# Audio tower: the routing weights' transpose moved to VectorE, a third buffer for sig and scaled, and the x3 banks turned by one

## The chip, the cores and the metric

The kernel runs on one core of a Trainium2 chip. The metric is the device time of one execution in microseconds. In the text PE is TensorE, DVE is VectorE, ACT is ScalarE, POOL is GpSimd and SP is the engine whose queue issues every DMA here.

## What is computed

128 sequences of 64 steps are turned into path signatures of depth 4 and projected to 128 features per step, which gives 128 x 63 = 8064 tokens. Two residual blocks follow: an attention within each sequence, and a feed-forward part with one shared expert and 64 routed ones, of which each token takes six. Most of the time goes into the second of them:

```python
scores = xf @ w_gate.T
top_vals, top_idx = jax.lax.top_k(scores, TOP_K)
expert_weights = jax.nn.softmax(top_vals, axis=-1)
comb = jnp.zeros(scores.shape, xf.dtype).at[jnp.arange(T)[:, None], top_idx].set(expert_weights)
x1 = jax.nn.silu(jnp.einsum('td,eid->tei', xf, w1))
x3 = jnp.einsum('td,eid->tei', xf, w3)
y = jnp.einsum('tei,eid->ted', x1 * x3, w2)
routed = jnp.einsum('ted,te->td', y, comb)
shared = jax.nn.silu(xf @ w_sg.T) * (xf @ w_su.T) @ w_sd.T
return (routed + shared).reshape(orig_shape)
```

Every expert is computed for every token, and comb, which is zero for the experts not chosen, scales the hidden values.

## The kernel before

**Two phases.** The first (to about 473 us) computes signatures and their projection, 63 steps in a row. The second has 16 groups of tokens, the first 384 columns wide, the others 512. The change touches the second.

**A group** is a loop over NQ = 34 pairs q of hidden blocks of 128 rows: q = 0 and 1 are the shared expert, each later q holds two routed experts. PE computes for pair q the gate product x1 (`x1_hi`, `x1_lo`: L1193, L1194, L1203), the up product x3 (`x3_hi`, `x3_lo`: L1199, L1200, L1207), and the down product of pair q - 4 (`down`: L1232, L1233, L1235). Each product is three matmuls, since operands are split into a high and a low part. The low part of x (x_lo) is needed by the third one only. For q = 0 PE runs x1_hi, x3_hi, x1_lo, x3_lo in this order, for the others x1 whole and then x3 whole.

**What follows PE on a pair**, each on its own queue, in program order:

- ACT: `silu` (L678) reads x1's bank and writes `sig[q % 2]`; `high_part` (L684), here hi(q), rounds the product into hid_hi. The order on ACT is silu(q), hi(q - 1), silu(q + 1), hi(q), and so on (HI_LAG = 1).
- POOL: `scale` (L537) multiplies sig by the routing weights in cbb into `scaled[q % 2]`, for q of 2 and more.
- DVE: `hidden` (L983) multiplies x3's bank by scaled (by sig for q < 2) in place; `low_part` (L989), here low(q), subtracts hid_hi from it. low(q - 1) comes after hidden(q) (LO_LAG = 1).

silu(q) waits for x1, and for the last reader of its sig buffer. scale(q) waits for silu(q), for cbb and for hidden(q - 2). x3_hi(q) waits for low of the last pair in the same x3 bank (`X3_SLOT`, L1292), x1_hi(q) for silu(q - 2). Eight PSUM banks are in use: two for x1, four for x3, one for y and one, `pa`, for the attention.

**The attention and routing of the next group** are spread over pairs 7 to 30 of the present one, by the table `RUN` (L1310): at a pair q the step is issued behind the work of that pair. On DVE, at the pairs of `AHEAD`, the order inside a pair is another: at q = 25, where `comb` stands, low(24), the comb steps (L954 to L960, the last writes `comb`, 126 tokens x 4 x 64 experts), then hidden(25).

**The routing weights' way.** At q = 28 PE transposes comb by two matmuls into pa (L1179), ACT copies pa to combT (L646), SP stores combT by two DMAs (L393, `store_comb`) to the DRAM array routing_weights (experts x tokens). SP then loads from it, spread over 64 partitions, the weights of four pairs at a time into one of two cbb buffers: eight batches a group, two DMAs each (L406, `load_batch`). Batch k serves pairs 4k + 2 to 4k + 5, and waits for the last reader of its buffer. SP's order at a group's end is: batch 7, store_comb of the next group, batches 0, 1 and 2 of the next group, the out stores of the group (L371), the h2c loads (L382). Batch 0 also waits for the stores to have landed. At k = 5 SP stores h2 and loads h_tok (L376, L366).

**The turn between two groups.** ACT writes the new x_hi (`x_high`, L668) at q = 33, ahead of silu(33), once the last x3 product of the group is out. DVE writes x_lo (`x_low`, L969) behind hidden(32), that is ahead of low(31). DVE transposes the finished y in 32x32 blocks (L996) at q = 2 of the next group.

Of the kernel before, what the change touches and what calls it, by code (L numbers as in the profile page):

```python
# [28 lines left out]
P = 128  # L29
# [4 lines left out]
NE = 64  # L34
# [55 lines left out]
def audio_tower(nc, x, tgrid, wt, bias, wq, wk, wvt, wgt, ffw, out):  # L90
    h_dram = nc.dram_tensor("h_tokens", (NB, T, D), F32).ap()
    comb_dram = nc.dram_tensor("routing_weights", (NE, NTOK), F32).ap()
    comb_store = comb_dram.rearrange("e (g a h t) -> g h e a t", g=NG, h=2, t=TT)
# [17 lines left out]
    with ExitStack() as ctx:  # L111
# [54 lines left out]
        sig = sb("sig", [P, 2, CW])  # L166
        scaled = sb("scaled", [P, 2, CW])
# [32 lines left out]
        hid_lo = sb("hid_lo", [P, HID_SLOTS, CW], F32R)  # L200
        rep = sb("rep", [P, 2, BATCH, P])
# [62 lines left out]
        s_tail = sem("s_tail")  # L264
        s_xr = sem("s_xr")
# [14 lines left out]
        def last_use(slots, g, q):  # L280

            d = 1
            while slots[(q - d) % NQ] != slots[q]:
                d += 1
            return g * NQ + q - d + 1

        def wait_apart(eng, s, value, place):


            eng.wait_ge(s, value)  # L290
            nc.vector.memset(spare[:, place:place + 1], 0.0)

# [4 lines left out]
        def _(sp):  # L297
# [52 lines left out]
            def load_rows(rows):  # L350

                sp.wait_ge(s_zero, 4)
# [89 lines left out]
        def _(pool):  # L442
# [74 lines left out]
            pool.wait_ge(s_zero, 4)  # L517
# [54 lines left out]
        def _(act):  # L572
# [47 lines left out]
            def act_step(g, name):  # L620
                if name == "xnT":
                    act.wait_ge(s_pe, g * 8 + 1)
                    nc.scalar.activation(xnT[:].rearrange("p a b -> p (a b)"), pa[:], ACT.Copy).then_inc(s_ac, 1)
                if name == "pT":
                    act.wait_ge(s_pe, g * 8 + 2)
                    nc.scalar.activation(pT[:].rearrange("p a b -> p (a b)"), pa[:], ACT.Copy).then_inc(s_ac, 1)
                if name == "exp":
                    for b in range(2):
                        act.wait_ge(s_dv, g * N_DV + DV["sub"] - 1 + b)
                        v = att[b * TP:(b + 1) * TP, :, b * TP:b * TP + T]  # L630
                        nc.scalar.activation(v, v, ACT.Exp).then_inc(s_ac, 1)
                if name == "x2T":
                    act.wait_ge(s_pe, g * 8 + 6)
                    compact(x2n[:], pa[:]).then_inc(s_ac, 1)
                if name == "score":
                    act.wait_ge(s_pe, g * 8 + 7)
                    nc.scalar.activation(score[0:TT, :, 0:NE],
                                         pa[0:TT, 0:PT * NE].rearrange("p (a e) -> p a e", a=PT),
                                         ACT.Copy).then_inc(s_ac, 1)
                if name == "gexp":  # L640
                    act.wait_ge(s_dv, g * N_DV + DV["gsub"])
                    nc.scalar.activation(pa[0:TT, PT * NE:2 * PT * NE], pa[0:TT, 0:PT * NE], ACT.Exp).then_inc(s_ac, 1)
                if name == "combT":
                    act.wait_ge(s_pe, g * 8 + 8)
                    after(act, s_comb, 32 * g)
                    nc.scalar.activation(combT[:].rearrange("p a t -> p (a t)"), pa[:, 0:GT // 2], ACT.Copy).then_inc(s_ac, 1)  # L646
# [6 lines left out]
            def append(g):  # L653

                act.wait_ge(s_ac, g * 8 + AC["x2T"])
                after(act, s_tail, g)
                nc.scalar.activation(xr[:, bass.ds(HEADROOM - g * GB, GT)], x2n[:], ACT.Copy).then_inc(s_xr, 1)

            def x_high(g):
                w = width(g)  # L660
                if isinstance(g, int) and g == 0:
                    act.wait_ge(s_ac, AC["x2T"])
# [25 lines left out]
            def pairs(g, qs, attention=False, prev=True):  # L688
                for q in qs:
# [7 lines left out]
                    if attention:  # L697
                        if q == RUN["tail"]:
                            tail(g + 1)
                        for name in NAMES:  # L700
                            if q == RUN[name]:
# [31 lines left out]
        def _(dve):  # L733
# [129 lines left out]
            dve.wait_ge(s_zero, 4)  # L863
# [19 lines left out]
            def dve_step(g, name):  # L883
# [10 lines left out]
                if name == "sub":  # L894

                    dve.wait_ge(s_pe, g * 8 + 3)
# [35 lines left out]
                if name == "top":  # L932
                    wait_apart(dve, s_ac, g * 8 + AC["score"], 2)
# [16 lines left out]
                if name == "comb":  # L950
                    dve.wait_ge(s_dv, base + DV["taken"])
                    dve.wait_ge(s_ac, g * 8 + AC["gexp"])
# [8 lines left out]
                                            ALU.mult).then_inc(s_dv, 1)  # L961

# [9 lines left out]
            def hidden(g, q):  # L972
# [70 lines left out]
        def _(pe):  # L1043
# [102 lines left out]
            def pe_step(g, name):  # L1146
                base = g * N_DV
                if name == "pe_xnT":
                    after(pe, s_ac, g * 8)
                    transpose_group(xn, pa, g, DV["xn1"]).then_inc(s_pe, 1)  # L1150
                if name == "pe_pT":
                    pe.wait_ge(s_ac, g * 8 + AC["xnT"])
                    nc.tensor.matmul(pa[:], qk_sb[:], xnT[:].rearrange("p a b -> p (a b)"), start=True,
                                     stop=True).then_inc(s_pe, 1)
                if name == "pe_score":
                    pe.wait_ge(s_ac, g * 8 + AC["pT"])
# [13 lines left out]
                if name == "pe_gate":  # L1170
                    pe.wait_ge(s_ac, g * 8 + AC["x2T"])
# [65 lines left out]
            def pairs(g, qs, attention=False, prev=True):  # L1237
                for q in qs:
# [29 lines left out]
            pe.wait_ge(s_ac, AC["combT"])  # L1268
# [33 lines left out]
for _name, _ops in (("var1", 8), ("xn1", 4), ("sub", 4), ("v", 4), ("h2", 1), ("var2", 8), ("xn2", 4),  # L1302
# [5 lines left out]
AC = {"xnT": 1, "pT": 2, "exp": 4, "x2T": 5, "score": 6, "gexp": 7, "combT": 8}  # L1308
# [4 lines left out]
       "taken": 24, "gexp": 24, "comb": 25, "pe_combT": 28, "combT": 28}  # L1313
# [31 lines left out]
```

## Time and profile before

| what | value |
|---|---|
| median of 3 runs | 1705.86 us (1705.62 to 1705.94) |
| the profiled execution | 1705.21 us, its span 1703.4 us |
| PE busy | 1670.7 us (98%), 7957 matmuls |
| DVE busy | 1292.6 us (76%) |
| ACT busy | 829.1 us (49%) |
| POOL busy | 989.5 us (58%) |
| chain that ended last | PE 92%, DVE 3%, issue 2%, POOL 1%, ACT 1%, DMA 1% |
| PE clock granted | 0.998 of full speed |
| DMA | 164.70 MB, 97 GB/s over the span |

Busy is the time in which an engine executes. Matmuls overlap in the records, so PE's progress is read from the distance between starts, not from durations. Waits are listed by the instruction that waited and what released it. The releaser is inferred: it is the last of the possible ones by the profile. A pair and an instruction are matched by counting L983, L989 and L1193 from x_high, which stands at q = 33.

### The profile page before, as it was taken

How to read it: one execution, taken by the hardware profiler on the slowest of the kernel's cores; microseconds unless marked ns; L12 is line 12 of the kernel's file. 1: busy time of each engine (PE TensorE's matmuls, PEld its weight loads, DVE VectorE, ACT ScalarE, POOL GpSimd, SP SyncE). 2: the span in 40 equal slices, each digit the busy share in tenths (PEclk: the TensorE clock that was granted, in tenths of full speed). 3: DMA queues.
4: the chain of work that ended last, by engine and by line, in shares of the span. 5: the costliest groups of instructions: out<-in, count | busy, mean ns of one | idle time of the engine just before them, and what ended most of it. 6: DMA issues, size and time to landing. Idle time of an engine off the chain costs nothing.

```text
span 1703.4 us, 30675 instructions
## 1 busy us (share of the span) xinstructions
PE 1670.7 (98%) x7957; PEld 1369.3 (80%) x7957; DVE 1292.6 (76%) x2997; ACT 829.1 (49%) x1477; POOL 989.5 (58%) x1126
## 2 busy tenths in 40 slices
PE   5999999999999999999999999999999999999998
PEld 4888888888878888888878788888878788888886
DVE  8888888888757777777777777777777777777765
ACT  2111111111136566666666666666656666665654
POOL 5666666665415555565555556566555556556555
PEclk9999999999999999999999999999999999999999
DMA  3001001100024555555564655565555555565463
GB/s 98 28 29 29 29 29 29 29 20 10 16 49 113 130 126 114 135 133 120 119 138 114 135 128 119 116 148 114 128 122 129 119 138 123 119 131 132 113 137 81
DMA packets 170270, 164.70 MB, mean 97 GB/s; under 512 B 77604, under 2 KB 106012, under 8 KB 170240
## 3 DMA queue, kind: packets, MB, share of 16 engines
q1 hardware_dynamic: 170240, 164.35, 42.2%
q8 instruction: 13, 0.21, 0.1%
q14 instruction: 17, 0.14, 0.0%
HBM read 149.82 MB, written 14.45 MB: 96 GB/s over the span
## 4 chain that ended last, share of the span: by engine, by line
PE 92%; DVE 3%; issue 2%; POOL 1%; ACT 1%; DMA 1%; POOLq 0%; SPq 0%; DVEq 0%; ACTq 0%
PE x_ps L1199 7%; PE x_ps L1193 7%; PE x_ps L1203 7%; PE x_ps L1207 7%; PE x_ps L1200 7%; PE x_ps L1194 7%; PE u_ps L1046 7%; PE u_ps L1048 7%; PE u_ps L1047 7%; PE y_ps L1235 6%; PE y_ps L1232 6%; PE y_ps L1233 6%; PE u_ps L1068 3%; PE ta_ps L1055 2%; PE pa L1132 2%
## 5 line engine op out<-in xcount | busy, mean ns | idle before, releaser
L537 POOL TENSOR_TENSOR scaled<-sig,cbb 128x512 f32<-128x512 f32 (+1 forms) x512 | 648.5, 1274 | 490.2 <-ACT sig L678 441.5
L983 DVE TENSOR_TENSOR x_ps<-x_ps,scaled 128x512 f32<-128x512 f32 (+1 forms) x512 | 350.8, 688 | 269.2 <-POOL scaled L537 266.3
L684 ACT ACTIVATE hid_hi<-x_ps 128x512 fp32r<-128x512 f32 (+1 forms) x544 | 322.3, 592 | 244.5 <-DVE x_ps L983 240.8
L678 ACT ACTIVATE sig<-x_ps 128x512 f32<-128x512 f32 (+1 forms) x544 | 322.2, 592 | 191.5 <-PE x_ps L1203 152.5
L989 DVE TENSOR_TENSOR hid_lo<-x_ps,hid_hi 128x512 fp32r<-128x512 f32 (+1 forms) x544 | 365.0, 671 | 27.1 <-ACT hid_hi L684 25.4
L1193 PE MATMUL x_ps<-x_hi,w_hi 128*128 128x512 f32 (+1 forms) x544 | 226.2, 416 | 0.6 <-ACT sig L678 0.5
L583 ACT ACTIVATE at_hi<-ta_ps 128x512 fp32r<-128x512 f32 x63 | 37.7, 598 | 375.9 <-PE t_ps L1057 375.9
L1199 PE MATMUL x_ps<-x_hi,w_hi 128*128 128x512 f32 (+1 forms) x544 | 213.6, 393 | 3.9 <-DVE hid_lo L989 3.8
L1235 PE MATMUL y_ps<-hid_lo,w_hi 128*128 128x512 f32 (+1 forms) x544 | 210.5, 387 | 0.3 <-DVE hid_lo L989 0.3
L1203 PE MATMUL x_ps<-x_lo,w_hi 128*128 128x512 f32 (+1 forms) x544 | 210.6, 387 | 0.0
L1194 PE MATMUL x_ps<-x_hi,w_lo 128*128 128x512 f32 (+1 forms) x544 | 210.4, 387 | 0.0
L1232 PE MATMUL y_ps<-hid_hi,w_hi 128*128 128x512 f32 (+1 forms) x544 | 210.3, 386 | 0.0
L1207 PE MATMUL x_ps<-x_lo,w_hi 128*128 128x512 f32 (+1 forms) x544 | 210.2, 386 | 0.0
L1200 PE MATMUL x_ps<-x_hi,w_lo 128*128 128x512 f32 (+1 forms) x544 | 210.0, 386 | 0.0
L1233 PE MATMUL y_ps<-hid_hi,w_lo 128*128 128x512 f32 (+1 forms) x544 | 209.8, 386 | 0.0
L1046 PE MATMUL u_ps<-ws_hi,at_hi 128*128 128x512 f32 x504 | 204.1, 405 | 5.9 <-DVE ws_lo L773 4.2
L822 DVE SCALAR_TENSOR_TENSOR h_sb<-u_ps,slot,h_sb 128x128 f32<-128x128 f32 x504 | 176.3, 350 | 31.3 <-PE u_ps L1068 15.4
L1048 PE MATMUL u_ps<-ws_lo,at_hi 128*128 128x512 f32 x504 | 197.9, 393 | 0.0
L1047 PE MATMUL u_ps<-ws_hi,at_lo 128*128 128x512 f32 x504 | 197.4, 392 | 0.0
L1199 PEld LDWEIGHTS x_ps<-x_hi,w_hi 128*128 128x128 f32 x544 | 102.0, 188 | 35.9 <-DVE hid_lo L989 16.5
L1193 PEld LDWEIGHTS x_ps<-x_hi,w_hi 128*128 128x128 f32 x544 | 102.4, 188 | 21.8 <-ACT sig L678 4.4
L1235 PEld LDWEIGHTS y_ps<-hid_lo,w_hi 128*128 128x128 f32 x544 | 102.1, 188 | 21.4 <-DVE hid_lo L989 1.1
(148 smaller groups left out, 2415.9 us busy)
## 6 DMA issues: line engine op xcount, KB each, us to landing
cbb<-routing_weights SPq DMA_DIRECT2D x240, 512.0 KB, 6.1
chunk<-ffw SPq DMA_DIRECT2D x16, 408.0 KB, 3.2
cbb<-routing_weights SPq DMA_DIRECT2D x14, 384.0 KB, 5.0
h_tokens<-h_sb SPq DMA_DIRECT2D x63, 64.0 KB, 1.5
h_attended<-h SPq DMA_DIRECT2D x32, 126.0 KB
h2c<-h_attended SPq DMA_DIRECT2D x60, 64.0 KB, 2.3
out<-y_sb SPq DMA_DIRECT2D x60, 64.0 KB, 3.6
h_tok<-h_tokens SPq DMA_DIRECT2D x30, 126.0 KB
```

The source lines that it names most:

```text
L537: nc.gpsimd.tensor_tensor(scaled[:, q % 2, 0:w], sig[:, q % 2, 0:w], cbb[:, k % 2, (q - 2) % BATCH, 0:w], ALU.mult).then_inc(s_sc, 1)
L684: nc.scalar.activation(hid_hi[:, k, 0:width(g)], x3_ps[:, X3_SLOT[q], 0:width(g)], ACT.Copy).then_inc(s_hi, 1)
L983: nc.vector.tensor_tensor(hid, hid, factor, ALU.mult).then_inc(s_h, 1)
L989: nc.vector.tensor_tensor(hid_lo[:, k, 0:w], x3_ps[:, X3_SLOT[q], 0:w], hid_hi[:, k, 0:w].bitcast(F32), ALU.subtract).then_inc(s_lo, 1)
L1046: nc.tensor.matmul(o, lhs_hi, rhs_hi, start=first, stop=False)
L1193: nc.tensor.matmul(o, w(0, q, w_hi), x_hi[:, 0:width(g)], start=True, stop=False)
L1194: nc.tensor.matmul(o, w(0, q, w_lo), x_hi[:, 0:width(g)], start=False, stop=False)
L1199: nc.tensor.matmul(o, w(1, q, w_hi), x_hi[:, 0:width(g)], start=True, stop=False)
L1200: nc.tensor.matmul(o, w(1, q, w_lo), x_hi[:, 0:width(g)], start=False, stop=False)
L1203: nc.tensor.matmul(x1_ps[:, q % 2, 0:width(g)], w(0, q, w_hi), x_lo[:, 0:width(g)], start=False, stop=True).then_inc(s_x1, 1)
L1207: nc.tensor.matmul(x3_ps[:, X3_SLOT[q], 0:width(g)], w(1, q, w_hi), x_lo[:, 0:width(g)], start=False, stop=True).then_inc(s_x3, 1)
L1235: nc.tensor.matmul(o, w(2, q, w_hi), hid_lo[:, k, 0:width(g)], start=False, stop=q == NQ - 1).then_inc(s_y, 1)
```

## The change

- From the second group on, comb is no longer transposed by PE and copied by ACT. DVE transposes it in 32x32 blocks into a new buffer combB (128 x 256) right behind the comb steps, at q = 25. comb gets a memset at the start, as its last two partitions are now read.
- SP stores combB by eight DMAs of 32 partitions x 4 x 32 (or 30) columns in place of two of 64 partitions x 2 x 126. A run in DRAM is 128 bytes (120) in place of 504.
- The first group keeps the old way. The semaphore counts are split in two for that (`pe_at`, `ac_at`).
- sig and scaled get three buffers in place of two, chosen by SIG_SLOT.
- X3_SLOT: pairs 0 to 5 stay on banks 0, 1, 2, 0, 1, 2. From pair 6 on the turn of four begins at bank 0 in place of bank 3.

```diff
         cbb = sb("cbb", [P, 2, BATCH, CW])
-        sig = sb("sig", [P, 2, CW])
-        scaled = sb("scaled", [P, 2, CW])
+        sig = sb("sig", [P, SIG_SLOTS, CW])
+        scaled = sb("scaled", [P, SIG_SLOTS, CW])
...
+        combB = sb("combB", [P, PT * NE])
...
             def store_comb(g):
-                sp.wait_ge(s_ac, g * 8 + AC["combT"])
-                for h in range(2):
-                    sp.dma_start(comb_store[g, h], combT[h * NE:(h + 1) * NE, :, :]).then_inc(s_comb, 16)
+                if isinstance(g, int) and g == 0:
+                    sp.wait_ge(s_ac, AC0["combT"])
+                    for h in range(2):
+                        sp.dma_start(comb_store[g, h], combT[h * NE:(h + 1) * NE, :, :]).then_inc(s_comb, 16)
+                    return
+                sp.wait_ge(s_cb, g)
+                for i in range(P // BK):
+                    nt = min(BK, TT - i * BK)
+                    for c in range(NE // BK):
+                        rows = comb_rows[g, c * BK:(c + 1) * BK, :, i * BK:i * BK + nt]
+                        cols = combB[i * BK:(i + 1) * BK, :].rearrange("p (a c t) -> p a c t", a=PT, c=NE // BK)
+                        sp.dma_start(rows, cols[:, :, c, 0:nt]).then_inc(s_comb, 16)
...
                 if k == 0:
-                    sp.wait_ge(s_comb, (g + 1) * 32)
+                    sp.wait_ge(s_comb, g * 128 + 32)
...
+            nc.gpsimd.memset(comb[:], 0.0).then_inc(s_zero, 1)
...
-                after(pool, s_h, n - 1)
+                after(pool, s_h, last_use(SIG_SLOT, g, q))
                 w = width(g)
-                nc.gpsimd.tensor_tensor(scaled[:, q % 2, 0:w], sig[:, q % 2, 0:w], cbb[:, k % 2, (q - 2) % BATCH, 0:w],
+                j = SIG_SLOT[q]
+                nc.gpsimd.tensor_tensor(scaled[:, j, 0:w], sig[:, j, 0:w], cbb[:, k % 2, (q - 2) % BATCH, 0:w],
                                         ALU.mult).then_inc(s_sc, 1)
...
-                if q in (2, 3):
-                    after(act, s_h, n - 1)
+                u = q - last_gap(SIG_SLOT, q)
+                if 0 <= u < 2:
+                    after(act, s_h, g * NQ + u + 1)
                 else:
-                    after(act, s_sc, g * (NQ - 2) + q - (1 if q < 2 else 3))
-                nc.scalar.activation(sig[:, q % 2, 0:width(g)], x1_ps[:, q % 2, 0:width(g)], ACT.Silu).then_inc(s_silu, 1)
+                    after(act, s_sc, g * (NQ - 2) + (u - 1 if u > 0 else u + 1))
+                nc.scalar.activation(sig[:, SIG_SLOT[q], 0:width(g)], x1_ps[:, q % 2, 0:width(g)], ACT.Silu).then_inc(s_silu, 1)
...
+                    if not first:
+                        dve.wait_ge(s_dv, base + k)
+                        dve.wait_ge(s_comb, g * 128 - 96)
+                        nc.vector.transpose(combB[:], comb[:].rearrange("p a e -> p (a e)")).then_inc(s_cb, 1)
...
-X3_SLOT = [0, 1, 2, 0, 1, 2] + [(q + 3) % X3_SLOTS for q in range(NQ - 6)]
-
+X3_SLOT = [0, 1, 2, 0, 1, 2] + [q % X3_SLOTS for q in range(NQ - 6)]
+
+SIG_SLOTS = 3
+SIG_SLOT = [0, 1, 0, 1] + [q % SIG_SLOTS for q in range(NQ - 4)]
...
-       "taken": 24, "gexp": 24, "comb": 25, "pe_combT": 28, "combT": 28}
+       "taken": 24, "gexp": 24, "comb": 25}
```

## Rows read from the trace of the kernel before

**Rows 1.** Windows, one group: length; PE, PEld, DVE, ACT, POOL busy; PEclk; DMA; GB/s

```profile
701.76:777.72 75.96, 75.72 (x359) 61.65 (x358) 57.01 (x127) 47.56 (x84) 44.64 (x38) 1.00 0.55 125
```

**Rows 2.** Waits of PE's weight loads from 560 us on: total, times, longest

```profile
PEld x_ps L1199 <- DVE hid_lo L989: 15.9, 29, 0.9
```

**Rows 3.** Timeline (start, us, instruction): x3_hi(7), x3_hi(8), low(5)

```profile
728.01 0.39 PE L1199 MATMUL x_ps<-x_hi,w_hi 128*128 128x512 f32 x1
...
730.05 0.39 PE L1199 MATMUL x_ps<-x_hi,w_hi 128*128 128x512 f32 x1
...
729.00 0.68 DVE L989 TENSOR_TENSOR hid_lo<-x_ps,hid_hi 128x512 fp32r<-128x512 f32 x1
```

**Rows 4.** Timeline, PE at the turn between two groups

```profile
713.13 0.39 PE L1194 MATMUL x_ps<-x_hi,w_lo 128*128 128x512 f32 x1
713.76 0.50 PE L1199 MATMUL x_ps<-x_hi,w_hi 128*128 128x512 f32 x1 [0.24 <-DVE hid_lo L989]
714.10 0.39 PE L1200 MATMUL x_ps<-x_hi,w_lo 128*128 128x512 f32 x1
...
715.63 0.50 PE L1199 MATMUL x_ps<-x_hi,w_hi 128*128 128x512 f32 x1
...
717.12 0.39 PE L1193 MATMUL x_ps<-x_hi,w_hi 128*128 128x512 f32 x1
```

**Rows 5.** Timeline, DVE at the same turn: x_low, low(31), low(32)

```profile
712.41 0.69 DVE L969 TENSOR_TENSOR x_lo<-xr,x_hi 128x512 fp32r<-128x512 f32 x1
713.02 0.68 DVE L989 TENSOR_TENSOR hid_lo<-x_ps,hid_hi 128x512 fp32r<-128x512 f32 x1
...
714.89 0.68 DVE L989 TENSOR_TENSOR hid_lo<-x_ps,hid_hi 128x512 fp32r<-128x512 f32 x1
```

**Rows 6.** Timeline, ScalarE at the same turn: x_high

```profile
711.75 0.63 ACT L668 ACTIVATE x_hi<-xr 128x512 fp32r<-128x512 f32 x1
```

**Rows 7.** Timeline, PE at the comb transposes, and x1_hi(30)

```profile
701.76 0.38 PE L1179 MATMUL pa<-ident,comb 126*128 126x126 f32 x2
...
704.06 0.39 PE L1193 MATMUL x_ps<-x_hi,w_hi 128*128 128x512 f32 x1
```

**Rows 8.** Source view of L996: durations min/median/max in ns

```profile
L996 DVE STREAM_TRANSPOSE yb<-y_ps x16: 573/716/717, 569.6 to 1697.5; 128x512 f32<-128x512 f32 x15, 128x384 f32<-128x384 f32 x1
```

**Rows 9.** Timeline: comb, hidden(25) and (26), low(26); silu(27); x3_hi(30)

```profile
699.42 0.42 DVE L960 TENSOR_TENSOR comb<-pa,grs 126x256 f32<-126x256 f32 x1
699.77 1.29 DVE L983 TENSOR_TENSOR x_ps<-x_ps,scaled 128x512 f32<-128x512 f32 x2
...
703.59 0.68 DVE L989 TENSOR_TENSOR hid_lo<-x_ps,hid_hi 128x512 fp32r<-128x512 f32 x1
...
700.98 0.59 ACT L678 ACTIVATE sig<-x_ps 128x512 f32<-128x512 f32 x1
...
704.75 0.39 PE L1199 MATMUL x_ps<-x_hi,w_hi 128*128 128x512 f32 x1
```

**Rows 10.** Source views L406 (batch 5, then batch 7) and L371: landing times

```profile
DMA to landing us min/median/max: 5.1/5.9/6.7
...
L406 SPq DMA_DIRECT2D cbb<-routing_weights x2: 599/599/599, 698.7 to 699.5; - x2
...
DMA to landing us min/median/max: 5.2/5.9/6.7
...
DMA to landing us min/median/max: 3.3/3.5/3.7
```

**Rows 11.** Timeline: scale(29) and (30), scale(2); SP's loads, batch 0 first

```profile
705.15 2.56 POOL L537 TENSOR_TENSOR scaled<-sig,cbb 128x512 f32<-128x512 f32 x2 [0.96 <-ACT sig L678]
...
718.85 1.28 POOL L537 TENSOR_TENSOR scaled<-sig,cbb 128x512 f32<-128x512 f32 x1 [4.59 <-ACT sig L678]
...
707.99 19.73 SPq L406 DMA_DIRECT2D cbb<-routing_weights  x6
```

**Rows 12.** Waits over the whole span, ScalarE's silu for GpSimd

```profile
ACT sig L678 <- POOL scaled L537: 37.0, 56, 0.9
```

More of the change, by code:

```diff
@@ L92, in audio_tower @@
     comb_dram = nc.dram_tensor("routing_weights", (NE, NTOK), F32).ap()
+    comb_rows = comb_dram.rearrange("e (g a t) -> g e a t", g=NG, t=TT)
     comb_store = comb_dram.rearrange("e (g a h t) -> g h e a t", g=NG, h=2, t=TT)
@@ L264, in audio_tower @@
         s_tail = sem("s_tail")
+        s_cb = sem("s_cb")
         s_xr = sem("s_xr")
@@ L278, in after, with last_gap @@
                 eng.wait_ge(s, value)
-        def last_use(slots, g, q):
+        def last_gap(slots, q):
             d = 1
@@ L284, in last_use @@
                 d += 1
-            return g * NQ + q - d + 1
+            return d
+        def last_use(slots, g, q):
+            return g * NQ + q - last_gap(slots, q) + 1
         def wait_apart(eng, s, value, place):
@@ L291, in wait_apart, with pe_at, ac_at @@
             nc.vector.memset(spare[:, place:place + 1], 0.0)
+        def pe_at(g, name):
+            return PE0[name] if isinstance(g, int) and g == 0 else (g - 1) * N_PE + PE0["combT"] + PE1[name]
+        def ac_at(g, name):
+            return AC0[name] if isinstance(g, int) and g == 0 else (g - 1) * N_AC + AC0["combT"] + AC1[name]
         block = ctx.enter_context(nc.Block())
@@ L350, in load_rows @@
             def load_rows(rows):
-                sp.wait_ge(s_zero, 4)
+                sp.wait_ge(s_zero, 5)
                 for j in range(RING):
@@ L516, in _ @@
                                   ident[:, 0:GB].rearrange("p (a b) -> p a b", b=2)).then_inc(s_sel, 1)
-            pool.wait_ge(s_zero, 4)
+            pool.wait_ge(s_zero, 5)
             pool.wait_ge(s_ready, 1)
@@ L621, in act_step @@
                 if name == "xnT":
-                    act.wait_ge(s_pe, g * 8 + 1)
+                    act.wait_ge(s_pe, pe_at(g, "xnT"))
                     nc.scalar.activation(xnT[:].rearrange("p a b -> p (a b)"), pa[:], ACT.Copy).then_inc(s_ac, 1)
                 if name == "pT":
-                    act.wait_ge(s_pe, g * 8 + 2)
+                    act.wait_ge(s_pe, pe_at(g, "pT"))
                     nc.scalar.activation(pT[:].rearrange("p a b -> p (a b)"), pa[:], ACT.Copy).then_inc(s_ac, 1)
@@ L632, in act_step @@
                 if name == "x2T":
-                    act.wait_ge(s_pe, g * 8 + 6)
+                    act.wait_ge(s_pe, pe_at(g, "x2T"))
                     compact(x2n[:], pa[:]).then_inc(s_ac, 1)
                 if name == "score":
-                    act.wait_ge(s_pe, g * 8 + 7)
+                    act.wait_ge(s_pe, pe_at(g, "gate"))
                     nc.scalar.activation(score[0:TT, :, 0:NE],
@@ L643, in act_step @@
                 if name == "combT":
-                    act.wait_ge(s_pe, g * 8 + 8)
-                    after(act, s_comb, 32 * g)
+                    act.wait_ge(s_pe, pe_at(g, "combT"))
                     nc.scalar.activation(combT[:].rearrange("p a t -> p (a t)"), pa[:, 0:GT // 2], ACT.Copy).then_inc(s_ac, 1)
@@ L653, in append @@
             def append(g):
-                act.wait_ge(s_ac, g * 8 + AC["x2T"])
+                act.wait_ge(s_ac, ac_at(g, "x2T"))
                 after(act, s_tail, g)
@@ L661, in x_high @@
                 if isinstance(g, int) and g == 0:
-                    act.wait_ge(s_ac, AC["x2T"])
+                    act.wait_ge(s_ac, AC0["x2T"])
                     src = x2n[:, 0:w]
@@ L700, in pairs @@
                         for name in NAMES:
-                            if q == RUN[name]:
+                            if q == RUN.get(name):
                                 act_step(g + 1, name)
@@ L862, in _ @@
             dve.wait_ge(s_ready, 1)
-            dve.wait_ge(s_zero, 4)
+            dve.wait_ge(s_zero, 5)
             def ts(o, i, a, b, op0, op1):
@@ L894, in dve_step @@
                 if name == "sub":
-                    dve.wait_ge(s_pe, g * 8 + 3)
+                    dve.wait_ge(s_pe, pe_at(g, "score"))
                     for b in range(2):
@@ L909, in dve_step @@
                     for b in range(2):
-                        dve.wait_ge(s_ac, g * 8 + AC["exp"] - 1 + b)
+                        dve.wait_ge(s_ac, ac_at(g, "exp") - 1 + b)
                         r = slice(b * TP, (b + 1) * TP)
@@ L920, in dve_step @@
                 if name == "h2":
-                    dve.wait_ge(s_pe, g * 8 + 5)
+                    dve.wait_ge(s_pe, pe_at(g, "out"))
                     if first:
@@ L932, in dve_step @@
                 if name == "top":
-                    wait_apart(dve, s_ac, g * 8 + AC["score"], 2)
+                    wait_apart(dve, s_ac, ac_at(g, "score"), 2)
                     for p in range(PT):
@@ L951, in dve_step @@
                     dve.wait_ge(s_dv, base + DV["taken"])
-                    dve.wait_ge(s_ac, g * 8 + AC["gexp"])
+                    dve.wait_ge(s_ac, ac_at(g, "gexp"))
                     k = DV["comb"]
@@ L977, in hidden @@
                     dve.wait_ge(s_silu, n + 1)
-                    factor = sig[:, q % 2, 0:width(g)]
+                    factor = sig[:, SIG_SLOT[q], 0:width(g)]
                 else:
                     dve.wait_ge(s_sc, g * (NQ - 2) + q - 1)
-                    factor = scaled[:, q % 2, 0:width(g)]
+                    factor = scaled[:, SIG_SLOT[q], 0:width(g)]
                 hid = x3_ps[:, X3_SLOT[q], 0:width(g)]
@@ L1148, in pe_step @@
                 if name == "pe_xnT":
-                    after(pe, s_ac, g * 8)
                     transpose_group(xn, pa, g, DV["xn1"]).then_inc(s_pe, 1)
                 if name == "pe_pT":
-                    pe.wait_ge(s_ac, g * 8 + AC["xnT"])
+                    pe.wait_ge(s_ac, ac_at(g, "xnT"))
                     nc.tensor.matmul(pa[:], qk_sb[:], xnT[:].rearrange("p a b -> p (a b)"), start=True,
@@ L1155, in pe_step @@
                 if name == "pe_score":
-                    pe.wait_ge(s_ac, g * 8 + AC["pT"])
+                    pe.wait_ge(s_ac, ac_at(g, "pT"))
                     for p in range(PT):
@@ L1170, in pe_step @@
                 if name == "pe_gate":
-                    pe.wait_ge(s_ac, g * 8 + AC["x2T"])
+                    pe.wait_ge(s_ac, ac_at(g, "x2T"))
                     for p in range(PT):
@@ L1247, in pairs @@
                         for name in NAMES:
-                            if q == RUN[name]:
+                            if q == RUN.get(name):
                                 pe_step(g + 1, name)
@@ L1267, in _ @@
             pairs(0, range(EARLY, EARLY + 1), prev=False)
-            pe.wait_ge(s_ac, AC["combT"])
+            pe.wait_ge(s_ac, AC0["combT"])
             pe.wait_ge(s_kept0, 3)
@@ L1306 @@
 N_DV = _n
-AC = {"xnT": 1, "pT": 2, "exp": 4, "x2T": 5, "score": 6, "gexp": 7, "combT": 8}
+AC0 = {"xnT": 1, "pT": 2, "exp": 4, "x2T": 5, "score": 6, "gexp": 7, "combT": 8}
+AC1 = {"xnT": 1, "pT": 2, "exp": 4, "x2T": 5, "score": 6, "gexp": 7}
+N_AC = 7
+PE0 = {"xnT": 1, "pT": 2, "score": 3, "v": 4, "out": 5, "x2T": 6, "gate": 7, "combT": 8}
+PE1 = {"xnT": 1, "pT": 2, "score": 3, "v": 4, "out": 5, "x2T": 6, "gate": 7}
+N_PE = 7
 RUN = {"tail": 8, "append": 30, "var1": 7, "rstd1": 8, "xn1": 9, "pe_xnT": 11, "xnT": 11, "pe_pT": 12, "pT": 12,
```

2 lines of the change are left out of this document (1 added, 1 removed).

## Prediction

> **What bounds the kernel now.** I read the stage window first: in the 75.96 us that one group of 512 token columns takes, PE is busy for 75.72 us and DVE for 57.01 us [rows 1]. Then the ends of PE's idle time. After the first group PE's weight loads wait 29 times for L989 (hid_lo), 15.9 us in all, and each time it is the first matmul of an x3 pair, L1199 [rows 2]. The timeline shows where these waits lie. In the middle of a group a pair takes nine matmuls in 2.04 us (728.01 to 730.05 [rows 3]), 0.227 us a step. At the turn from one group to the next, the 14 steps from 713.13 to 717.12 last 3.99 us instead of 14 x 0.227 = 3.17: **0.82 us are lost at the turn** [rows 4]. Elsewhere in a group of 512 columns I found no step that waits for data: what a group takes over 34 x 2.04 us is the attention and routing matmuls. So the time is PE's instruction count plus this one stall, and a gain on any other engine counts only where it releases PE.
>
> **Where the stall comes from.** x3_hi(q) waits until L989 has read the bank's last user. Before the change pair 0 takes the bank of pair 31 and pair 1 that of pair 32, three pairs back. DVE's low part of pair 31 stands in its queue behind x_low (712.41), which waits for the new x_hi (ScalarE 711.75), so it ends at 713.02 + 0.68 = 713.70, and PE starts at 713.76. The low part of pair 32 ends at 714.89 + 0.68 = 715.57, and PE starts at 715.63 [rows 4 to 6].
>
> **Part 1, X3_SLOT.** Pairs 0, 1 and 2 now take the banks of pairs 30, 31 and 32, four back. x3_hi(0) then needs pair 30's low part, done before x_low starts. x3_hi(1) needs pair 31's, 713.70, and comes up on PE after 715.0. Late next would be x_lo (ready at 712.41 + 0.69 = 713.10, wanted four matmuls after the group's first, near 713.8) and x_hi (ready at 712.38, wanted near 712.9): both in time [rows 5, 6]. So I take the whole 0.82 us. The three-bank stretch is not gone: it moves from pairs 0 to 5 to pairs 3 to 8. Newly exposed are pairs 6, 7 and 8. The tightest is x3_hi(8) at 730.05, which now needs pair 5's low part, done at 729.00 + 0.68 = 729.68: 0.3 us to spare after the usual 0.06 for the signal [rows 3]. There DVE is paced by PE itself, so the distance should hold. Gain 0.82 us a turn, 15 turns: 12.3 us.
>
> **Part 2, the transpose leaves PE and ScalarE.** From the two comb transposes at 701.76 to x1_hi(30) at 704.06 PE takes 2.30 us for what is otherwise 2.04: they cost 0.26 us a group [rows 7]. ScalarE loses combT, which stands beside PE's work and releases nothing that is late: for it I count nothing.
>
> **Part 3, the transpose on DVE.** No 128x256 block transpose is in the trace. The 32x32 transpose of yb takes 573 ns for 384 columns and 716 ns for 512 [rows 8], so 1.12 ns a column and 144 ns fixed: 430 ns for 256. It waits for comb's own result. comb starts at 699.42 and takes 0.42, and today hidden(25) starts at 699.77, before comb has drained [rows 9]. With the transpose, start 699.87, end 700.30: hidden(25) at 700.22 to 700.30, **0.45 to 0.53 us later**. Bounds: nothing (if DVE had slack), and 0.79 us (if it took as long as the 512-column one).
>
> What is queued behind it: hidden(25), hidden(26), low(25), and through them ScalarE's hi(25) and silu(27), GpSimd's scale(27) and so on. And DVE has no slack here: both products run back to back behind the routing steps. silu(27) ran from 700.98 for 0.59, to 701.57 [rows 9]. x1_hi(29) needs it, and without the comb transposes PE reaches x1_hi(29) at 701.76. The margin of 0.19 is less than the delay. With 0.49 of delay silu(27) ends at 702.06, PE starts at 702.11, and its second matmul comes 0.34 after instead of 0.227, as behind the stall at 713.76 to 714.10 [rows 4]. PE loses 0.35 + 0.11 = 0.46 us where it had gained 0.26: **net +0.20**, and with some slower steps after a restart I take +0.24. x3_hi(30), at 704.75 today, needs low(26), which ends at 703.59 + 0.68 = 704.27 and then at 704.76. PE comes there near 704.9, so that wait is just covered [rows 9]. The delay of 0.24 us that x_hi inherits at the turn is what PE inherits too, so the margins of part 1 stand. In the first, 384-column group the result is about the same.
>
> The Trainium skill (VectorE: DVE Perf Modes, "The three transpose paths") puts a 128x128 bf16 transpose at 390 ns on TensorE and 311 ns on VectorE, which speaks for the move. By that difference, as an estimate, two such tiles would be 0.16 us a group cheaper. By the rows the move is a loss, because what counts is where DVE's queue stands, not the two durations.
>
> **Part 4, eight stores for two.** SP has issued batch 7's two loads (698.7 and 699.5, 0.8 us apart) before them, and the stores become ready near 700.3, three pairs earlier than behind combT. Eight issues, at most 0.8 us apart as the loads are, end by 707. Runs of 128 bytes land later than long ones: the out stores, 64 KB in such runs, take 3.3 to 3.7 us [rows 10]. So the routing weights are in memory by 710.5 at the latest, and the next group's batch 0 loads, at 707.99 today, start between 707 and 710.5. These are two loads 0.8 us apart, each landing after up to 6.7 us, so the second is in between 714.5 and 718.0. scale(2), at 718.85 today and 0.6 earlier then, waits for it [rows 10, 11]. At the middle (708.7) there are 2 us to spare. I cost it at nothing. If that cover were gone, what is missing would go on to hidden(2), low(1) behind it, and x3_hi(4), which waits for low(1).
>
> **Part 5, three buffers for sig and scaled.** ScalarE is labelled as waiting 37.0 us for POOL's scaled [rows 12], which looks like what a third buffer removes. But ScalarE's queue is silu(q), hi(q-1), silu(q+1). hi(q-2) stands ahead of silu(q) and itself waits for hidden(q-2), hence for scale(q-2), which is what silu(q) waited for. scale(q) follows silu(q), so its wait for hidden(q-2) was met as well. The waits that are loosened never ended last. Cost and gain: 0. The one memset of comb joins GpSimd's five before the first group, a stretch in which PE still works on the last tokens of the first phase: 0 too, and a few tenths of a microsecond once if it is not covered.
>
> **The sum.** Per group -0.82 + 0.24 = -0.58 us, rounded down to -0.56 for the two odd ends; x 15 = **-8.4 us**. The profiled execution took 1705.21 us (its span of 1703.4 and 1.8 around it), so 1696.8. The median of the runs shown lies 0.65 above that execution: **1697.5**.
>
> **The rivals.**
> (a) Both gains: DVE takes the transpose up and PE does not see it. -0.82 - 0.26 = -1.08 a group, -16 us, 1689.7. For it: DVE has 19 us idle in a group [rows 1]. Against it: the 0.19 us margin at silu(27). Chance 0.13.
> (b) The third buffer pays: the 37.0 us of label are real, and the loop over ScalarE, GpSimd and DVE tightens, so that silu(27)'s lateness is taken up. It ends where (a) does, 1690. Against it: the program order in part 5. Chance 0.05.
> (c) The three-bank stretch only moves its stall, to pairs 6 to 8. If low(5) comes 0.6 us later than today (for instance as the turn is now tighter), PE loses 0.3 + 0.11 = 0.41 there, and the gain shrinks to 0.58 - 0.41 = 0.17 a group: 1703.3. With a second such stall beside it the group is 0.24 us longer: 1709.5. For it: only 0.3 us of room. Against it: DVE waits for GpSimd before each of these products, not for its own queue. Chance 0.14.
> (d) Slower: the eight stores hold up batch 7. Its loads go out at 698.7 and 699.5 and land after 5.2 to 6.7 us, the second near 706.2; the pair of scales at 705.15 is followed at once by scale(30), the first user, at 706.42 [rows 10, 11]. The stores go out from 700.4 on. Eight stores of 32 x 4 runs are 1024 short runs, twice those of one out store, which lands in 3.7 us. If they took turns with the loads and held them up by about 2 us, hi(31) and x_hi would be 2 us late less the 0.2 at batch 7 and 0.5 at x_hi that are free, and PE would lose 1.3 us a group: 1705.9 + 15 x (1.3 - 0.58) = 1716.7. It turns slower than before from 1.3 us of delay on (0.7 free and 0.58 gained). The Trainium skill (DMA: Bandwidth & Descriptors, "Why small descriptors are slow (HBM only)") says that short descriptors into HBM carry a fixed cost each, which speaks against this change. Against it the trace: batch 5, which has two stores and two loads right behind it, lands in 5.1 to 6.7, and batch 7, which has none, in 5.2 to 6.7 [rows 10]. What is issued later does not delay it. Chance 0.10.
> (e) The move of banks does nothing, as something else holds x3_hi(0): 1705.9 + 3.6 = 1709.5. Chance 0.03.
>
> **How the numbers follow.** My forecast has 0.55: 1697.5, and with DVE's delay between 0.3 and 0.79 us it runs from 1694 to 1702. The range holds it, (a), (b) and most of (c): 1689.5 to 1704.5. 0.2% are 3.4 us, about what a measurement of this kernel can tell from no change. Faster: forecast 0.53, (a), (b), part of (c): 0.74. Same: the rest of the forecast and most of (c): 0.11. Slower: (d), (e) and the rest of (c): 0.15.
>
> **What will show it.** Part 1: no L1199 waiting for L989 at a turn, and 3.2 us in place of 3.99. Part 1's cost: a wait of L1199 at pairs 6 to 8. Part 3: a transpose of 0.43 us, x1_hi(29) waiting for silu, once a group, with 0.3 to 0.4 us. Part 5: the same durations, and labels on POOL's scaled that stay or change names without PE noticing. The forecast is wrong if x1_hi(29) does not wait (then (a)), or if scale(30) or scale(2) waits for cbb (then (d)).

## The result, and the profile after

The changed kernel takes **1696.87 us** (median of 6 runs, 1695.74 to 1697.9) beside 1705.74 us for the one before (median of 6, 1703.88 to 1706.98). The ratio is 0.995, 95% interval 0.9937 to 0.9962: 0.5% faster, and clear of the noise. The forecast was 1697.5. The profiled execution took 1695.92 us.

The longest waits of PE's weight loads, from 560 us on (total, times, longest):

```profile
PEld x_ps L1222 <- ACT sig L704: 12.9, 27, 0.7
PEld pa L1189 <- issue: 5.0, 14, 0.4
PEld x_ps L1223 <- issue: 3.3, 14, 0.2
PEld pa L1171 <- DVE xn L892: 3.1, 13, 0.2
```

L1222 is x1_hi and L704 is silu. The line that led this list before, x3_hi (now L1228) waiting for low_part with 29 waits and 15.9 us [rows 2], is gone. Another stands in its place. Of its 27 waits, 13 of 0.24 us each stood there before the change too, where the same list has:

```profile
PEld x_ps L1193 <- ACT sig L678: 3.1, 13, 0.2
```

They follow a product of the attention (L1153 before), and PE's own timeline shows no idle time at them. The other 14, of 0.70 us each, are new. One stall was removed and one was made.

PE's timeline at the turn between two groups, where x1_hi(0) is at 709.85, x1_hi(1) at 711.21 and x1_hi(2) at 713.25:

```profile
709.85 0.39 PE L1222 MATMUL x_ps<-x_hi,w_hi 128*128 128x512 f32 x1
710.08 0.39 PE L1223 MATMUL x_ps<-x_hi,w_lo 128*128 128x512 f32 x1
710.31 0.39 PE L1228 MATMUL x_ps<-x_hi,w_hi 128*128 128x512 f32 x1
...
711.21 0.39 PE L1222 MATMUL x_ps<-x_hi,w_hi 128*128 128x512 f32 x1
...
713.25 0.39 PE L1222 MATMUL x_ps<-x_hi,w_hi 128*128 128x512 f32 x1
```

From the second matmul of pair 0 to x1_hi(2) it is 713.25 - 710.08 = 3.17 us in place of 3.99 [rows 4], and x3_hi(0) follows its predecessor after 0.23. DVE's low(31) ends at 709.97 + 0.68 = 710.65, after x3_hi(0) has begun: it no longer matters there.

The same kernel around the comb steps. DVE: comb, its transpose (L991), hidden(25) and (26), low(25). ACT: hi(25), silu(27). PE: the last matmul of pair 28, x1_hi(29), and the one behind it:

```profile
696.01 0.42 DVE L986 TENSOR_TENSOR comb<-pa,grs 126x256 f32<-126x256 f32 x1
696.57 0.45 DVE L991 STREAM_TRANSPOSE combB<-comb 128x256 f32<-128x256 f32 x1
696.93 1.27 DVE L1013 TENSOR_TENSOR x_ps<-x_ps,scaled 128x512 f32<-128x512 f32 x2
698.27 0.69 DVE L1019 TENSOR_TENSOR hid_lo<-x_ps,hid_hi 128x512 fp32r<-128x512 f32 x1
...
697.63 0.60 ACT L710 ACTIVATE hid_hi<-x_ps 128x512 fp32r<-128x512 f32 x1 [2.90 <-DVE x_ps L1013]
698.13 0.59 ACT L704 ACTIVATE sig<-x_ps 128x512 f32<-128x512 f32 x1
...
698.11 0.39 PE L1264 MATMUL y_ps<-hid_lo,w_hi 128*128 128x512 f32 x1
698.77 0.50 PE L1222 MATMUL x_ps<-x_hi,w_hi 128*128 128x512 f32 x1 [0.28 <-ACT sig L704]
699.11 0.40 PE L1223 MATMUL x_ps<-x_hi,w_lo 128*128 128x512 f32 x1
```

hidden(25) now starts 0.92 us after comb, where it was 0.35 [rows 9]. silu(27) ends at 698.72 and x1_hi(29) starts at 698.77: 0.66 us behind L1264, 0.43 more than the usual step. The next step is 0.34, 0.11 more.

SP's queue, and the landing times of batch 7 (ahead of the stores), of the stores (L417) and of batch 0:

```profile
695.29 1.38 SPq L430 DMA_DIRECT2D cbb<-routing_weights  x2
697.17 3.90 SPq L417 DMA_DIRECT2D routing_weights<-combB  x8
704.95 18.91 SPq L430 DMA_DIRECT2D cbb<-routing_weights  x6
...
DMA to landing us min/median/max: 5.1/6.0/6.8
...
DMA to landing us min/median/max: 3.0/4.3/5.5
...
DMA to landing us min/median/max: 4.9/5.6/6.3
```

Batch 7 with eight stores behind it lands in 5.1 to 6.8 us, beside 5.2 to 6.7 with none [rows 10]. The stores are out in 3.9 us, but the last of them lands so late that batch 0 starts at 704.95.

**The period of a group** says all this in one number. It is the distance between two starts of x_high, the write of x_hi. Before, the one of [rows 6] at 711.75 is followed in the timeline by:

```profile
787.71 0.63 ACT L668 ACTIVATE x_hi<-xr 128x512 fp32r<-128x512 f32 x1
```

After the change, two of them in turn:

```profile
708.69 0.63 ACT L693 ACTIVATE x_hi<-xr 128x512 fp32r<-128x512 f32 x1
784.19 0.63 ACT L693 ACTIVATE x_hi<-xr 128x512 fp32r<-128x512 f32 x1
```

75.96 became 75.50 us. Over the 13 groups behind the first of 512 columns the mean is 75.965 before and 75.48 after.

### The profile page after: what moved, and what is told of

The parts are those of the page before. It is cut to its first block, busy times and chain, and to the rows that moved or that the text cites. A ratio compares the mean times of both kernels' runs of the same rounds, so it can differ in the third digit from the quotient of the medians.

```text
span 1694.1 us, 30860 instructions
## 1 busy us (share of the span) xinstructions
PE 1662.4 (98%) x7927; PEld 1367.6 (81%) x7927; DVE 1298.4 (77%) x3012; ACT 830.0 (49%) x1462; POOL 990.4 (58%) x1127
## 4 chain that ended last, share of the span: by engine, by line
PE 83%; DMA 4%; issue 3%; DVE 3%; ACT 3%; POOL 2%; SPq 1%; DVEq 0%; POOLq 0%; ACTq 0%
PE u_ps L1076 7%; PE u_ps L1078 7%; PE u_ps L1077 7%; PE x_ps L1222 6%; PE x_ps L1232 6%; PE x_ps L1223 6%; PE x_ps L1228 6%; PE x_ps L1236 6%; PE x_ps L1229 6%; PE y_ps L1261 6%; PE y_ps L1264 6%; PE y_ps L1262 6%; PE u_ps L1098 3%; DMA cbb<-routing_weights 3%; PE ta_ps L1085 2%
## 5 line engine op out<-in xcount | busy, mean ns | idle before, releaser
L704 ACT ACTIVATE sig<-x_ps 128x512 f32<-128x512 f32 (+1 forms) x544 | 321.6, 591 | 172.1 <-PE x_ps L1232 118.3
L1222 PE MATMUL x_ps<-x_hi,w_hi 128*128 128x512 f32 (+1 forms) x544 | 226.5, 416 | 5.1 <-ACT sig L704 5.0
L1264 PE MATMUL y_ps<-hid_lo,w_hi 128*128 128x512 f32 (+1 forms) x544 | 210.4, 387 | 0.6 <-DVE hid_lo L1019 0.6
L1228 PE MATMUL x_ps<-x_hi,w_hi 128*128 128x512 f32 (+1 forms) x544 | 210.7, 387 | 0.1
L1222 PEld LDWEIGHTS x_ps<-x_hi,w_hi 128*128 128x128 f32 x544 | 102.4, 188 | 32.3 <-ACT sig L704 14.9
L1264 PEld LDWEIGHTS y_ps<-hid_lo,w_hi 128*128 128x128 f32 x544 | 102.1, 188 | 21.7 <-DVE hid_lo L1019 1.3
L1228 PEld LDWEIGHTS x_ps<-x_hi,w_hi 128*128 128x128 f32 x544 | 102.1, 188 | 21.6 <-DVE hid_lo L1019 0.6
```

Of the source, the lines that this page charges most:

```text
L704: nc.scalar.activation(sig[:, SIG_SLOT[q], 0:width(g)], x1_ps[:, q % 2, 0:width(g)], ACT.Silu).then_inc(s_silu, 1)
L1222: nc.tensor.matmul(o, w(0, q, w_hi), x_hi[:, 0:width(g)], start=True, stop=False)
L1228: nc.tensor.matmul(o, w(1, q, w_hi), x_hi[:, 0:width(g)], start=True, stop=False)
L1264: nc.tensor.matmul(o, w(2, q, w_hi), hid_lo[:, k, 0:width(g)], start=False, stop=q == NQ - 1).then_inc(s_y, 1)
```

## The experiments

All periods are means over the 13 groups behind the first of 512 columns, read as above, except for the sixteen stores, where the first of the 13, of 80.49 us, is left out. Where the text says what a pair takes, it is the mean time from its x1_hi to that of the next pair, over the same groups. Each run was compared with runs of the kernel before on its chip, and its ratio is to those.

| kernel | median us | ratio to before (95%) | period us | against before |
|---|---|---|---|---|
| before | 1705.74 | | 75.965 | |
| the change | 1696.87 | 0.995 (0.9937 to 0.9962) | 75.48 | -0.48 |
| x3 turn alone | 1692.5 | 0.9925 (0.9912 to 0.9939) | 75.20 | -0.76 |
| change without the x3 turn | 1709.1 | 1.0023 (1.0012 to 1.0034) | 76.24 | +0.28 |
| change, two sig buffers | 1698.29 | 0.9961 (0.9948 to 0.9975) | 75.53 | -0.43 |
| third buffer alone | 1704.03 | 0.9997 (0.9988 to 1.0006) | 75.95 | -0.02 |
| transpose at q = 26 | 1689.15 | 0.9904 (0.9889 to 0.9919) | 74.87 | -1.09 |
| the same without the x3 turn | 1700.89 | 0.9972 (0.9962 to 0.9982) | 75.75 | -0.21 |
| two transposes at q = 25 | 1701.62 | 0.9982 (0.9972 to 0.9991) | 75.78 | -0.18 |
| two transposes at q = 26 | 1689.88 | 0.991 (0.9895 to 0.9925) | 74.90 | -1.07 |
| sixteen stores | 1711.54 | 1.0042 (1.0027 to 1.0058) | 75.94 | -0.02 |

**The x3 turn alone.** To the kernel before:

```diff
-X3_SLOT = [0, 1, 2, 0, 1, 2] + [(q + 3) % X3_SLOTS for q in range(NQ - 6)]
+X3_SLOT = [0, 1, 2, 0, 1, 2] + [q % X3_SLOTS for q in range(NQ - 6)]
```

> The kernel before with the new X3_SLOT and nothing else. Theory (PE's stall at the turn between groups comes from the three-bank reach of pairs 0 and 1, and costs 0.82 us a turn; the transposes on PE and the two stores stay): 15 x 0.82 = 12.3 us off, about 1693.4 beside 1705.7, which is faster than the whole change. L1199 no longer waits for L989 at the turn. Rival (e), something else holds x3_hi(0): no change, 1705.7. Rival (c), the stall moves to pairs 6 to 8: 1699 to 1705, with L1199 waiting for L989 there.

1692.5 us, 4.4 us faster than the whole change. One line brings more than all of it. In the view of L989 (low_part), those that wait for it in the whole execution (total, times):

```profile
  PEld x_ps L1199: 0.8, 3
```

Three waits of x3_hi are left in the whole second phase, all of them before 560 us. From there on there is none, where there were 29. So neither does the stall stay (rival e) nor does it move to pairs 6 to 8 (rival c).

**The change without the x3 turn.** The changed kernel with the old X3_SLOT line.

> The whole change, but X3_SLOT as before. Theory (moving the transpose to VectorE at q = 25 takes 0.26 us a group off PE and gives about 0.54 back at x1_hi(29), which waits for silu(27); the stores and the third buffers cost nothing): 15 x 0.28 = 4.2 us slower than before, about 1709.9. Rival (the move off PE is itself a gain, and the wait at x1_hi(29) is only part of the turn's stall in another place): 1701 to 1704.

0.23% slower than before, with an interval that leaves 1 out. The period is 0.28 us longer. So the rest of the change is a loss. It sits where the transpose's move puts it: from x1_hi(28) to x1_hi(29) PE takes 2.48 us in place of 2.18. Both ways of measuring the turn agree: 0.76 alone, and 76.24 - 75.48 = 0.76 inside the change.

**Two buffers, and the third alone.** The first is the change with `SIG_SLOTS = 2`. The second is the kernel before with SIG_SLOTS, SIG_SLOT and the waits of the change's diff for sig and scaled.

> The whole change, but SIG_SLOTS = 2, so sig and scaled have two buffers again. Theory (the looser waits never ended last, since ScalarE's own order implies them): the same as the change within 0.1%, about 1696.9. Rival (b), the third buffer pays (ScalarE is labelled as waiting 51.8 us for POOL's scaled even after the change): 3 us slower or more, 1700 and up.

> The kernel before with three buffers for sig and scaled and nothing else. Theory: within 1 us of before, 1704.7 to 1705.7; the period of a group shrinks from 75.96 by at most 0.09 us, as scale(6) starts 0.08 us earlier. Rival (b), the labels on POOL's scaled are real waits: 3 us or more off.

The medians move by 0.08% and 0.03%, which these runs cannot tell from nothing. The period moves by 0.05 and 0.02 us a group. That is small, but its place can be found. silu(6), the first silu of a group that writes the third buffer, is at 726.25 before, 14.50 us after x_high [rows 6]. With the third buffer alone it comes 14.42 us after it:

```profile
726.25 0.60 ACT L678 ACTIVATE sig<-x_ps 128x512 f32<-128x512 f32 x1 [0.67 <-POOL scaled L537]
...
710.47 0.63 ACT L673 ACTIVATE x_hi<-xr 128x512 fp32r<-128x512 f32 x1
724.89 0.60 ACT L684 ACTIVATE sig<-x_ps 128x512 f32<-128x512 f32 x1 [0.59 <-POOL scaled L542]
```

GpSimd's scale(6), the layer norm and the transposes of xn (q = 11) are all 0.08 us earlier behind it, and PE waits less for them (L1171's wait on xn in the changed kernel is 3.1 us in 13 times, 4.1 before). From x1_hi(11) to x1_hi(12) PE takes 2.51 us in each of the three kernels with two buffers, and 2.42 to 2.44 us in each of those with three. In the kernel with the third buffer alone, pairs 13 and 14 give back 0.05 us of that. Why silu(6) starts sooner is open: scale(4), for which it had to wait, was over 2 us earlier in both. The label does not tell it either. It names POOL's scaled in both, and the wait of silu for it, 37.0 us before [rows 12], is longest in the fastest kernel:

```profile
ACT sig L704 <- POOL scaled L563: 58.9, 84, 1.0
```

**The transpose one pair later.** To the changed kernel:

```diff
-                    if not first:
-                        dve.wait_ge(s_dv, base + k)
-                        dve.wait_ge(s_comb, g * 128 - 96)
-                        nc.vector.transpose(combB[:], comb[:].rearrange("p a e -> p (a e)")).then_inc(s_cb, 1)
+                if name == "turn" and not first:
+                    dve.wait_ge(s_dv, base + DV["comb"])
+                    dve.wait_ge(s_comb, g * 128 - 96)
+                    nc.vector.transpose(combB[:], comb[:].rearrange("p a e -> p (a e)")).then_inc(s_cb, 1)
...
-       "taken": 24, "gexp": 24, "comb": 25}
+       "taken": 24, "gexp": 24, "comb": 25, "turn": 26}
...
-AHEAD = {RUN["v"]: ("steps", "low", "product"), RUN["comb"]: ("low", "steps", "product")}
+AHEAD = {RUN["v"]: ("steps", "low", "product"), RUN["comb"]: ("low", "steps", "product"),
+         RUN["turn"]: ("product", "low", "steps")}
```

> The whole change, with VectorE's transpose of comb moved from q = 25 (ahead of hidden(25)) to q = 26, behind hidden(26) and low(25), where VectorE idles 1.2 us waiting for GpSimd. Theory: silu(27) is as early as before the change, x1_hi(29) does not wait, and both gains stay: 0.82 + 0.26 = 1.08 us a group off the kernel before, 16 us, about 1689.5. Rival (PE's wait at x1_hi(29) has another cause than the transpose's place, for instance scale(27) behind the stores): as the change, 1696.9.

1689.15 us, 1% under the kernel before. The same kernel, run once more:

> The best version once more, beside its part on the same chip: 1689.2, within 0.1%.

1689.02 us, ratio 0.9906 (0.9891 to 0.9921). The timelines of the first of the two, DVE and then PE around x1_hi(29) at 774.22:

```profile
771.89 0.43 DVE L986 TENSOR_TENSOR comb<-pa,grs 126x256 f32<-126x256 f32 x1
772.23 1.29 DVE L1013 TENSOR_TENSOR x_ps<-x_ps,scaled 128x512 f32<-128x512 f32 x2
773.59 0.69 DVE L1019 TENSOR_TENSOR hid_lo<-x_ps,hid_hi 128x512 fp32r<-128x512 f32 x1
774.20 0.43 DVE L991 STREAM_TRANSPOSE combB<-comb 128x256 f32<-128x256 f32 x1
775.45 0.70 DVE L1013 TENSOR_TENSOR x_ps<-x_ps,scaled 128x512 f32<-128x512 f32 x1 [0.82 <-POOL scaled L563]
...
773.99 0.39 PE L1264 MATMUL y_ps<-hid_lo,w_hi 128*128 128x512 f32 x1
774.22 0.40 PE L1222 MATMUL x_ps<-x_hi,w_hi 128*128 128x512 f32 x1
774.45 0.40 PE L1223 MATMUL x_ps<-x_hi,w_lo 128*128 128x512 f32 x1
```

The same instruction, with the same duration, now lies in DVE's wait for scale(27), of which 0.82 us are still left behind it. PE goes through x1_hi(29) at its usual step.

**Its parts.** The same kernel with the old X3_SLOT line:

> The version with the transpose at q = 26, but X3_SLOT as before. Theory (the two gains are independent: 0.76 us a group for the x3 turn, as the run of that part alone gave, 0.26 to 0.35 for the transposes off PE): 15 x 0.76 = 11.4 us more than 1689.2, so 1700.6, which is 5 us less than before. Rival (the transposes off PE bring nothing by themselves): 1705.6.

1700.89 us, 0.21 us a group less than before. This kernel has the third buffer too. Beside the kernel with the third buffer alone, the transposes off PE are worth 75.95 - 75.75 = 0.20 us a group. They show at pairs 28 and 29, which take 2.05 and 2.07 us in place of 2.18 and 2.17.

Together with the turn it is 1.09, 0.12 us more than 0.76 + 0.21. PE's timeline tells where the 0.12 lies. Pairs 13 and 14 become 0.04 to 0.05 us longer with the turn, with the third buffer and with both, so this is lost once and not twice. Pairs 30 and 31 take 4.13 us together in this kernel, and 4.08 to 4.10 with the turn. Why either happens was not isolated.

**The transpose done twice.** The first of the two goes to a buffer combC that nobody reads, at q = 25 in the change, and at q = 26 in the version above.

```diff
+        combC = sb("combC", [P, PT * NE])
...
+                        nc.vector.transpose(combC[:], comb[:].rearrange("p a e -> p (a e)"))
                         nc.vector.transpose(combB[:], comb[:].rearrange("p a e -> p (a e)")).then_inc(s_cb, 1)
```

> The whole change with VectorE's transpose of comb done twice at q = 25, the first into a buffer that nobody reads. Theory (what VectorE does between comb and hidden(25) reaches PE one for one, by hi(25), silu(27) and x1_hi(29)): 0.36 to 0.45 us more a group, 5.4 to 6.8 us more than the change's 1696.9, so 1702.3 to 1703.7, and x1_hi(29) starts about 1.05 us after L1264 in place of 0.66. Rival (VectorE's 18 us of idle time in a group take it up): 1696.9.

> The version with the transpose at q = 26 behind low(25), with the transpose done twice there. Theory (it lies in VectorE's wait for GpSimd's scale(27), of which 0.8 us are left behind one transpose): the same as with one, 1689.2. Rival (VectorE's work costs PE wherever it stands near the end of a group): 5 to 7 us more, 1695.

At q = 25 the period rises by 75.78 - 75.48 = 0.30 us, and x1_hi(29) comes 0.99 us after L1264 in place of 0.66. That is 0.33 for the 0.33 by which the second transpose moves hidden(25): it starts 775.37 - 774.12 = 1.25 us after comb, in place of 0.92.

```profile
774.12 0.42 DVE L987 TENSOR_TENSOR comb<-pa,grs 126x256 f32<-126x256 f32 x1
774.67 0.45 DVE L992 STREAM_TRANSPOSE combC<-comb 128x256 f32<-128x256 f32 x1
775.04 0.40 DVE L993 STREAM_TRANSPOSE combB<-comb 128x256 f32<-128x256 f32 x1
775.37 1.26 DVE L1015 TENSOR_TENSOR x_ps<-x_ps,scaled 128x512 f32<-128x512 f32 x2
```

At q = 26 it costs 0.03 us a group and 0.7 us in all, the noise of the medians. The same 0.4 us of VectorE are dear in one place and nearly free a pair later.

**Sixteen stores.** The version with the transpose at q = 26, every store issued a second time into an array that nobody reads (`i` counts to 8, the second four with `twin_rows`), and the counts of s_comb doubled.

> The version with the transpose at q = 26, with every store of combB issued a second time, into a DRAM array that nobody reads: sixteen stores a group, and batch 0 waits for all. Theory (the eight stores are free only because batch 0's second load lands 2.1 us before scale(2) needs it; sixteen are issued in 7.8 us in place of 3.9 and land later too): batch 0 starts near 711, lands near 718, scale(2) is 2 to 3 us late, hidden(2), low(1) and x3_hi(4) with it. PE loses 1.5 to 2.9 us a group, 22 to 43 us in all: 1711 to 1732. Rival (the stores and loads share the engines so that the time to landing does not move batch 0): 1689.2 to 1692.

1711.54 us, 22 more than without them. SP and GpSimd at one turn, where x_hi was written at 718.32:

```profile
709.14 3.92 SPq L420 DMA_DIRECT2D routing_weights<-combB  x8
713.17 3.73 SPq L420 DMA_DIRECT2D routing_twin<-combB  x8
718.26 16.06 SPq L433 DMA_DIRECT2D cbb<-routing_weights  x6
...
725.72 2.53 POOL L566 TENSOR_TENSOR scaled<-sig,cbb 128x512 f32<-128x512 f32 x2 [4.88 <-DMA cbb<-routing_weights]
```

scale(2) waits for batch 0, and PE for it by low(1). From PE's waits, weight loads:

```profile
PEld x_ps L1231 <- DVE hid_lo L1022: 22.7, 15, 4.4
```

L1231 is x3_hi. The period rises by 75.94 - 74.87 = 1.07 us in most groups; the first two periods are 79.94 and 80.49 us. The 1.07 is less than the 1.5 to 2.9 us a group that were expected, and the total reaches the lower edge of 1711 only by the two dear turns. Batch 0 starts 3.0 us later against x_high than with eight stores, but scale(2) only 1.1, since 2 us were free.

## Why the prediction was right

**Part 1, the x3 turn.** The stall went wholly and did not come back. The turn took 3.17 us as forecast. Over a whole group the gain is 0.76 in place of 0.82 us: pairs 13 and 14, with the score products of the attention, take 0.04 to 0.05 us more. Why was not isolated.

**Parts 2 and 3, the transpose.** The mechanism was right: silu(27) late, x1_hi(29) waiting, once a group. Its size was not. This term of the sum was put at +0.24 us a group. With two sig buffers it measures 75.53 - 75.20 = +0.33 beside the turn. With three the change reads +0.28 (75.48 - 75.20), since the third buffer gives 0.05 back. Without the turn it is +0.30, from 75.945 with the third buffer alone to 76.24. The error is in DVE's lateness, given as 0.45 to 0.53 and measured 0.57 (0.92 - 0.35). The duration was right (0.45 beside 0.43). What was missed is that the transpose starts 0.14 us after comb ends, where comb's earlier steps follow each other after 0.03 to 0.04. PE's loss at x1_hi(29) was 0.54 in place of 0.46.

**Part 4, the stores.** Free, as said. Batch 7 was not held up, and scale(2) did not wait in the steady groups: batch 0's second load was in at 705.8 + 6.3 = 712.1, silu(2) ended at 714.73. The issues were quicker than the bound (3.9 us against 6.4) and the landings slower (up to 5.5 us against 3.7), and the two errors largely cancelled. The sixteen stores show that the cover is real and about 2 us deep. The rule of the Trainium skill on short descriptors (DMA: Bandwidth & Descriptors, "Why small descriptors are slow (HBM only)") was weighed as rival (d). The trace agrees with it in direction: an out store of 64 KB in runs of 128 bytes lands after a median of 3.5 us [rows 10], one of combT with 63 KB in runs of 504 bytes after 2.2. The eight new stores, of 15 to 16 KB, take 4.3, but they are also issued one right behind the other, which was not separated. None of it reaches PE.

**Part 5, the third buffer.** 0 was forecast, and the medians cannot tell what came from it. The periods can: 0.02 us a group by itself and 0.05 inside the change, some 0.3 to 0.8 us in all. So the statement that the loosened waits never ended last missed a small term: at silu(6) the third buffer gains 0.08 us, although scale(4) was long done by program order, as argued. It pays because PE did wait for data elsewhere in a group, against the prediction's reading that no other step does. Before the change the transposes of xn (q = 11) start 0.29 us behind the matmul ahead of them (737.30 and 737.59), 0.06 more than the usual step.

**The sum.** The measured terms of a group are -0.76 for the turn, +0.33 for the transpose with its stores and -0.05 for the third buffer, which is -0.48. 15 x 0.48 = 7.2 us, where 8.4 was forecast. The medians differ by 8.9, nearer to the forecast than its working deserves: that the median came within 0.7 us of it is in part luck. Of the 9.3 us between the two spans (1703.4 and 1694.1), 2.1 lie ahead of the first x_high (560.62 and 558.50). The run with two buffers, whose code is nearly the same, has that at 560.59, so this part differs from run to run, and no effect of the change is shown in it. The rivals: (a) is what the transpose at q = 26 then did, 1689.15 where 1689.7 was worked out. (b), (c), (d) and (e) did not occur.

The table of the Trainium skill on transposes (VectorE: DVE Perf Modes, "The three transpose paths") puts VectorE ahead of TensorE by duration, for one 128x128 tile of bf16. The trace of this case, with float32, does not show that order: the two tiles cost PE 0.26 us [rows 7] and VectorE 0.43 to 0.45. The move paid all the same once it stood where VectorE was waiting: +0.28 us a group at q = 25, -0.21 at q = 26, with the x3 turn left out of both and the third buffer in both.

## What to carry to other kernels

Where one engine is busy nearly all the time, look for the few steps of it that are longer than the usual one, and ask of each which buffer's turn it waits for. Here the turn was rotated so that pairs 0 to 2, whose banks are freed late, take the banks used longest ago. It cost one line and brought 0.75%. Moving work off the bound engine was a gain here only with its new place in a wait of the other engine, and the place is read from that engine's timeline: a pair's distance decided between a loss and a gain.

A label that says who ended a wait is not a buffer that is missing. Where program order already implies the wait, another buffer changed next to nothing here (0.02 to 0.05 us a group), under a label of 37.0 us.

## What the runs showed that was not expected

- The block transpose starts 0.14 us after the instruction it depends on (comb ends 696.43, L991 starts 696.57), where its neighbours need 0.03 to 0.04. In the program it stands behind two semaphore waits (s_dv and s_comb) and each neighbour behind one, so it is open whether the instruction or the second wait makes the difference. In the version at q = 26, where comb is long done, it starts before low(25) has drained (774.20 against 774.28).
- SP issues each of the eight stores in 0.32 us, and the two of combT took 0.64 us each (0.35 us for the out stores at one turn). What makes the difference was not tried.
- Sixteen stores instead of eight cost 5.6 to 5.7 us in each of the first two turns and 1.1 us in the later ones. Why the first are dearer was not looked into.
